# A fused attention and expert kernel: where a batch's last value chunk, its ranks and its query stand in each engine's program

**Trace summary.** How to read it: one execution, slowest core, us unless ns; L and a number is a source line. 1 busy time by engine, 2 the same in 40 slices (tenths; PEclk the granted TensorE clock), 3 DMA queues, 4 the chain that set the end, 5 groups by cost and what they waited for, 6 DMA issues and landing times.

```text
span 232.5 us, 5003 instructions
## 1 busy us (share of the span) xinstructions
PE 181.0 (78%) x1637; PEld 133.0 (57%) x1637; DVE 127.6 (55%) x469; ACT 103.5 (45%) x284; POOL 93.4 (40%) x128
## 2 busy tenths in 40 slices
PE   0479788997979995898686987998977999999000
PEld 0335234544446442564355977888967999998000
DVE  2456733822835366363777377868607556551065
ACT  0330344163061531507442576456654666665071
POOL 1029180084000472006703753377775555555200
PEclk9999889996788999599998899999999999999755
DMA  4799800000000010001113111223232222200194
GB/s 125 261 340 322 241 3 0 3 0 0 3 0 3 16 55 26 0 4 34 48 45 80 60 47 42 75 80 116 82 103 70 67 60 68 67 30 27 36 369 136
DMA packets 22840, 18.26 MB, mean 79 GB/s; under 512 B 2874, under 2 KB 20368, under 8 KB 22815
## 3 DMA queue, kind: packets, MB, share of 16 engines
q1 hardware_dynamic: 19391, 13.19, 19.3%
q0 software_dynamic: 2272, 4.22, 5.2%
q10 hardware_dynamic: 1152, 0.54, 0.9%
HBM read 12.08 MB, written 6.31 MB: 79 GB/s over the span
## 4 chain that ended last, share of the span: by engine, by line
PE 54%; DVE 18%; ACT 9%; issue 7%; DMA 6%; DVEq 1%; ACTq 1%; POOL 0%; POOLq 0%; SPq 0%
PE ring L604 12%; PE ring L616 12%; PE ring L429 6%; PE ring L406 4%; DMA bo<-in_L_xattn_bout_dram 4%; ACT pT L692 4%; PE o_ps L447 3%; PE ring L381 2%; PE ring L473 2%; PE s_ps L451 2%; PE ring L389 2%; DVE mx L875 2%; PE ring L594 2%; DMA yy<-expert_results 2%; ACT hT L775 2%
## 5 line engine op out<-in xcount | busy, mean ns | idle before, releaser
L775 ACT ACTIVATE hT<-ring,w_now 128x128 f32<-128x128 f32 x156 | 44.7, 371 | 26.7 <-PE ring L604 26.7
L1179 POOL DMA_INDIRECT rows_by_expert<-rows,slot x32 | 31.4, 983 | 59.1 <-issue 31.7
L1204 POOL DMA_INDIRECT expert_results<-yt,xg x39 | 39.2, 1005 | 31.7 <-DVE yt L1080 25.6
L604 PE MATMUL ring<-xgT,w_now 128*128 128x128 f32 x312 | 42.5, 280 | 5.3 <-issue 2.9
L616 PE MATMUL ring<-w_now,hT 128*128 128x128 f32 x312 | 41.8, 277 | 1.0 <-ACT hT L775 0.9
L604 PEld LDWEIGHTS ring<-xgT,w_now 128*128 128x128 f32 x312 | 38.7, 195 | 6.2 <-issue 3.3
L616 PEld LDWEIGHTS ring<-w_now,hT 128*128 128x128 f32 x312 | 37.9, 192 | 1.9 <-ACT hT L775 1.8
L692 ACT ACTIVATE pT<-ring 103x1024 f32<-103x1024 f32 (+1 forms) x24 | 23.7, 1020 | 30.1 <-PE ring L433 30.1
L875 DVE TENSOR_REDUCE mx<-ring 128x8 f32<-128x616 f32 x32 | 24.3, 795 | 18.2 <-PE ring L406 18.1
L406 PE MATMUL ring<-kblk,qT 32*128 32x308 f32 x128 | 23.9, 599 | 2.7 <-ACT pT L692 2.0
L429 PE MATMUL ring<-qT,kblk 32*103 32x512 f32 (+1 forms) x96 | 18.9, 685 | 4.6 <-DVE mx L875 3.6
(11 more groups left out here) (138 smaller groups left out, 206.9 us busy)
## 6 DMA issues: line engine op xcount, KB each, us to landing
xg<-rows_by_expert SPq DMA_DIRECT2D x39, 64.5 KB, 1.8
w_sb<-in_L_ffn_W_dram SPq DMA_DIRECT2D x1, 2048.0 KB, 10.1
w_sb<-in_L_ffn_W_dram SPq DMA_DIRECT2D x4, 512.0 KB, 9.5
yy<-expert_results SPq DMA_DIRECT2D x4, 512.0 KB, 5.0
x_sb<-in_x_dram SPq DMA_DIRECT2D x4, 256.0 KB, 10.8
out_dram<-x_sb SPq DMA_DIRECT2D x4, 256.0 KB, 2.3
cst<-in_constants_dram SPq DMA_DIRECT2D x1, 783.0 KB, 9.4
expert_results<-yt,xg POOLq DMA_INDIRECT x39, 2.3
```

What stands on the lines that cost most here:

```text
L604: mm = pe.matmul(up_ps[j % 2][:, k * P:k * P + P], w1_now[:, u, k * P:k * P + P], xgT[:, u, :], start=True, stop=True, skip_group_check=True)
L775: last = act.activation(hT[:, u, k * P:k * P + P], up_ps[j % 2][:, k * P:k * P + P], ACT.Relu, bias=w1_now[:, u, F + k:F + k + 1])
L1179: pool.indirect_dma_start(out=rows_dram, out_offset=bass.IndirectOffsetOnAxis(ap=slot[:, b % 2, k, t:t + 1], axis=0), in_=rows[:, b % 2, k ...
L1204: pool.indirect_dma_start(out=y_dram, out_offset=bass.IndirectOffsetOnAxis(ap=xg[:, r, D:ROWW].bitcast(i32), axis=0), in_=yt[:, r, :], in_ ...
```

**Old kernel.**

| what | measured |
|---|---|
| time, median of 3 runs | 236.92 us |
| the profiled execution: its own time, its span | 234.39 us, 232.5 us |
| PE, DVE, ACT, POOL busy, share of the span | 78%, 55%, 45%, 40% |
| stretch 26 to 47 us (batch 0): PE busy, DVE busy, granted clock | 18.40, 10.79, 0.92 |
| stretch 47 to 76 us (batch 1) | 25.90, 13.91, 0.82 |
| stretch 76 to 104 us (batch 2) | 23.55, 15.02, 0.88 |
| stretch 104 to 124 us (batch 3, without a next one) | 15.35, 12.52, 1.00 |
| stretch 175 to 214 us (experts) | 37.95, 21.39, 1.00 |
| DVE makes the first table of tiles (L969 to L985) | 115.58 to 118.04 us |
| ACT copies the first `mT` / PE's first query of batch 1 | after 26.86 us, 0.60 us / 26.86 us, 1.45 us |

**Reference program.**

```python
# x: (4, 512, 128), ctx: (4, 77, 128)
q = (layernorm(x) @ Wq.T).reshape(B, SQ, 16, 8)
kv = (ctx @ Wkv.T).reshape(B, SKV, 2, 16, 8)
att = softmax(einsum('bxhd,byhd->bhxy', q, k) * 8 ** -0.5)
x = x + tanh(g_xattn) * (einsum('bhxy,byhd->bxhd', att, v) @ Wout.T + bout)
xs = layernorm(x)
weights, sel = top_k(xs @ Wg, 2)            # 8 experts
out = sum_k softmax(weights)_k * (relu(xs @ W1[e_k] + b1[e_k]) @ W2[e_k] + b2[e_k])
x = x + tanh(g_ffn) * out
```

**Change tried.** The third value chunk of batch b now stands behind `turn_max(b + 1)` in PE's program, and the ranks of batch p behind the first two scores of the batch after. `query(n + 1)` is made at the end of a batch's turn (and `query(1)` ahead of the loop). `spread` and `project` move behind two pieces of the next maxima; DVE takes `maxima(n, 2..3)` ahead of the residual, and in the last batch the first counts and table ahead of it. `pv_done` now counts chunks, and the exponentials of chunk c wait for chunk c of the batch before alone.

```diff
--- before.py
+++ after.py
@@ -221,14 +221,16 @@
         block = st.enter_context(nc.Block())
 
         items = [("wqk", 0), ("ctx", 0), ("wvo", 0), ("k", 0), ("xn", 0), ("q", 0), ("b1", 0)]
-        items += [("mx", 0, i) for i in range(4)] + [("v", 0)] + [("mx", 0, i) for i in range(4, 8)] + [("xn", 1)]
+        items += [("mx", 0, i) for i in range(4)] + [("v", 0)] + [("mx", 0, i) for i in range(4, 8)] + [("xn", 1), ("q", 1)]
         for b in range(B):
             n, p = b + 1, b - 1
-            steps = [("mt", b), ("q", n), ("st", b, 0), ("st", b, 1), ("rb", p), ("mx", n, 0), ("mx", n, 1), ("st", b, 2), ("st", b, 3),
-                     ("out", p), ("mx", n, 2), ("mx", n, 3), ("st", b, 4), ("st", b, 5), ("mx", n, 4), ("mx", n, 5), ("v", n), ("xs", p),
-                     ("mx", n, 6), ("mx", n, 7), ("xn", n + 1), ("lg", p), ("rk", p)]
-            items += [s for s in steps if 0 <= s[1] < B and not (b == B - 1 and s[0] in ("xs", "lg", "rk"))]
-        items += [("count", 1), ("tiles", 0)]
+            steps = [("mt", b), ("st", b, 0), ("st", b, 1), ("rk", p - 1), ("mx", n, 0), ("mx", n, 1), ("rb", p), ("st", b, 2), ("st", b, 3),
+                     ("mx", n, 2), ("mx", n, 3), ("out", p), ("st", b, 4), ("st", b, 5), ("mx", n, 4), ("mx", n, 5), ("v", n), ("xs", p),
+                     ("mx", n, 6), ("mx", n, 7), ("xn", n + 1), ("lg", p), ("q", n + 1)]
+            if b == B - 1:
+                steps.insert(4, ("count", 1))
+            items += [s for s in steps if s[0] == "count" or 0 <= s[1] < B and not (b == B - 1 and s[0] in ("xs", "lg"))]
+        items += [("tiles", 0)]
         items += [("xs", B - 2), ("lg", B - 2), ("rk", B - 2), ("count", 2)]
         items += [("rb", B - 1), ("out", B - 1), ("xs", B - 1), ("lg", B - 1), ("rk", B - 1), ("count", 3)]
         BY_ACT = ("wqk", "ctx", "wvo", "xn", "q", "b1", "mt", "st", "rb", "xs")
@@ -451,8 +453,7 @@
                         mm = pe.matmul(s_ps[QD * t:QD * t + QD, 0:P], C("esum")[0:n, c * P + QD * g:c * P + QD * g + QD],
                                        pT[0:n, c, g, t * P:t * P + P], start=c == 0 and g == 0,
                                        stop=c == CH - 1 and g == GROUPS - 1, skip_group_check=True)
-                if c == CH - 1:
-                    mm.then_inc(pv_done, 1)
+                mm.then_inc(pv_done, 1)
 
             def spread(b):
 
@@ -533,6 +534,8 @@
             for i in range(4, 8):
                 max_scores(0, i)
             turn_xn(1)
+            query(1)
+
             def count(b):
 
                 pe.wait_ge(cast_done, b + 1)
@@ -545,22 +548,26 @@
                 n, p = b + 1, b - 1
                 more, after = n < B, p >= 0
                 turn_max(b)
-                if more:
-                    query(n)
+                if after:
+                    weigh(p, 2)
                 scores(b, 0)
                 scores(b, 1)
-                if after:
-                    spread(p)
+                if p >= 1:
+                    rank(p - 1)
                 if more:
                     max_scores(n, 0)
                     max_scores(n, 1)
+                else:
+                    count(1)
+                if after:
+                    spread(p)
                 scores(b, 2)
                 scores(b, 3)
-                if after:
-                    project(p)
                 if more:
                     max_scores(n, 2)
                     max_scores(n, 3)
+                if after:
+                    project(p)
                 weigh(b, 0)
                 scores(b, 4)
                 scores(b, 5)
@@ -568,8 +575,6 @@
                     max_scores(n, 4)
                     max_scores(n, 5)
                     value(n)
-                else:
-                    count(1)
                 if after:
                     turn_xs(p)
                 if more:
@@ -580,9 +585,10 @@
                 weigh(b, 1)
                 if after:
                     logits(p)
-                weigh(b, 2)
-                if after:
-                    rank(p)
+                if n + 1 < B:
+                    query(n + 1)
+            weigh(B - 1, 2)
+            rank(B - 2)
             count(2)
 
             def x_turn(j):
@@ -688,7 +694,7 @@
                 n = CLEN[c]
                 arrived("st", b, i)
                 if b and h == 0:
-                    act.wait_ge(pv_done, b)
+                    act.wait_ge(pv_done, CH * (b - 1) + c + 1)
                 act.activation(pT[0:n, c, HALF * h:HALF * h + HALF, :], banks("st", b, i)[0:n, :, :], ACT.Exp).then_inc(act_read, 1)
 
             def take_recip(b):
@@ -736,12 +742,11 @@
             arrived("b1", 0)
             copy(w1_sb[:, :, F:], bank("b1", 0)[:, 0:E * KF].rearrange("p (e k) -> p e k", k=KF))
             take_xn(1)
+            take_q(1)
             for b in range(B):
                 n, p = b + 1, b - 1
                 more, after = n < B, p >= 0
                 take_max(b)
-                if more:
-                    take_q(n)
                 exps(b, 0)
                 exps(b, 1)
                 if after:
@@ -757,6 +762,7 @@
                     second_rows(p)
                 if n + 1 < B:
                     take_xn(n + 1)
+                    take_q(n + 1)
             def x_copy(j):
 
                 u, _, _ = tile(j)
@@ -889,7 +895,7 @@
 
             def invert(b):
 
-                dve.wait_ge(pv_done, b + 1)
+                dve.wait_ge(pv_done, CH * (b + 1))
                 if b:
                     arrived("rb", b - 1)
                 dve.reciprocal(rsum[:], s_ps[:, 0:P]).then_inc(recip_done, 1)
@@ -1041,25 +1047,33 @@
                 more, after = n < B, p >= 0
                 if after:
                     invert(p)
-                    attend(p)
+                if p >= 1:
+                    place(p - 1)
                 if more:
                     maxima(n, 0)
                     maxima(n, 1)
+                else:
+                    counts(1)
+                if after:
+                    attend(p)
+                if more:
+                    maxima(n, 2)
+                    maxima(n, 3)
+                else:
+                    dve.wait_ge(ld_c, 16)
+                    table(1)
                 if after:
                     residual(p)
                     stats2(p)
                     root2(p)
                 if more:
-                    for i in range(2, 6):
-                        maxima(n, i)
+                    maxima(n, 4)
+                    maxima(n, 5)
                     value_block(n)
                     maxima(n, 6)
                     maxima(n, 7)
                     split(n)
                 else:
-                    dve.wait_ge(ld_c, 16)
-                    counts(1)
-                    table(1)
                     taken(1)
                     dve.wait_ge(ld_e, 16 * (2 + KF))
                     for j in range(U - 2):
@@ -1068,7 +1082,7 @@
                     stats1(3)
                 if after:
                     route(p)
-                    place(p)
+            place(B - 2)
             counts(2)
 
             def result(j, ex):
```

**Outcome.** Run time went up by 2.7%.

The changed kernel took 242.88 us (median of 4 runs, 242.42 to 245.01) against 236.74 before (4 runs, 236.47 to 237.38). The ratio is 1.0273, with a 95% interval of 1.0207 to 1.0338. The forecast was 231.5 us.

A forecast was written before the change was run, and what follows sets the result against it. PE was taken to bound the loop over the batches. Gains of 0.8 + 5 + 2 + 0.5, about 8 us, less 2.5 us for possible new `norm2` waits, gave 231.5 us, range 227.5 to 236.5.

The forecast's parts named there:

- the query of 1.45 us leaves the path: At batch 0, the query leaves the path and ACT's 0.6 us copy of the maxima replaces it, winning 0.8 us.
- gives back: In batch 3, the 2.5 us table ahead of the residual cancels the turn's 1 us gain; perhaps 0.5 us stay.
- 3.6 us of waits for DVE's maxima: Batches 1 and 2: PE's 3.6 us of waits for maxima taken behind `attend` or the residual should go.
- half of 2.9 us for exponentials: Batches 1 and 2: half of PE's 2.9 us of waits for exponentials should go.
- 1 to 3 us of low clock: Slow projection matmuls behind a 1.22 us wait should partly speed up without it, winning 1 to 3 us.
- the step of 5 us: Batches 1 and 2: PE's removed waits for maxima and half of those for exponentials together win about 5 us.
- The turn to batch 3: There the third value chunk fills PE's waits of 0.69 us for `mT` and 0.3 for ranks, 1 us.
- The way to slower that the forecast named: `norm2` waits some 2 us in each of three batches, PE's clock falls behind each, 240 us; slower had chance 0.09.

**Why the prediction was wrong.**

**The main cause: the moved query delays batch 0 and leaves PE at its lower level through it.** The forecast said that the query of 1.45 us leaves the path at batch 0 and 0.8 us is won. This step failed. The query now stands ahead of the maxima's transpose and waits for ACT's copy of the next batch's rows, the transpose waits for the query, and ACT copies the query's result ahead of the maxima's: three in-order steps that had overlapped. From the transposes of the next batch's rows to batch 0's first scores it took 5.05 us in all six traces with the query ahead, and 3.66 and 3.81 us in the two with the query behind that were at the lower level there too. So the place of the query costs 1.2 to 1.4 us of the 2.0 by which batch 0's scores came later in the first pair of traces. The rest is a spell at the higher level from 24 to 27 us, which the trace of the kernel before has and eight of ten traces lack, with the same program on PE up to there.

The larger part is the level. In five traces with the query ahead PE's matmuls kept double length until 39 to 43 us, and batch 1's scores started at 52.7 to 53.7 us. In four with it behind PE was at the higher level from 29 to 31 us on, and they started at 47.9 to 48.8. In a sixth with the query ahead, unused matmuls filled part of PE's two waits of 0.7 us at the start (0.26 and 0.53 us were left): the rise came at 30 us, batch 0 took 18.96 us instead of 23.50, and batch 1's scores came at 49.4. That shows what the level costs in batch 0, with the order of the change. It is one trace, so it supports the reading that these short waits hold the level down, and doesn't prove it. The Trainium skill, page "TensorE: Matmul & The Clock Gate", section "A second HAM failure mode: psum-queue depth-cycling", tells of a kernel in which short idles between groups of matmuls made the clock go back and forth. Here the clock didn't go back and forth but rose late, so no run here shows that case.

By time: with the query's move alone, the old kernel took 243.84 us against 235.82, ratio 1.0348 (1.0260 to 1.0436). Of that loss 4.5 us had come by batch 1's scores in its trace. It also holds 1.9 us of new waits for the maxima's copy, which the third value chunk fills in the full change, so it is more than the query's share in the change. That share is about 5 of the 8.5 us by which the first pair of traces parts up to the experts: 1.2 to 1.4 ahead of batch 0's scores and 3.6 within batch 0. It is called the main cause because it is the only part whose move alone lost time clear of noise.

**The second cause: the table in the last batch.** The forecast saw that the table of 2.5 us now stands ahead of the residual on DVE and said that this "gives back" 1 us. The direction was right and the size was wrong, for want of the clock. Batch 3 up to the first expert matmul grew from 19.96 to 25.15 us. Batch 2's normed rows came 1.9 us later in their turn, PE's wait for them was 4.19 us instead of 2.69, and then 9.4 us of matmuls ran at the lower level. With three unused matmuls in that wait, the rows came as late but batch 3 took 21.12 us: 4.0 us are the level. With the table put back behind the residual the rows came 1.3 us earlier, the wait was 2.85 us and batch 3 took 21.41; the other 0.6 us of the 1.9 are the rest of the new order. In five traces with the table ahead and the wait left open batch 3 took 23.4 to 26.1 us, in four with the table behind 20.0 to 23.6. Later rows by 1.3 to 1.8 us show in each comparison. The larger part depends on whether and how long the level falls: with a wait of 2.7 us it didn't fall in the kernel before and fell in the one with the query moved alone. By time the table's move alone showed no loss (238.57 us against 239.51), so this cause rests on traces.

**Waits of PE in batches 1 and 2: the named ones went, but PE's idle time grew.** The forecast said that 3.6 us of waits for DVE's maxima go, with half of 2.9 us for exponentials, 5 us in all, and 1 to 3 us of low clock with them. The 3.6 us did go, and 1.2 of the 2.9. But the maxima's matmuls now stand ahead of `spread` and `project` in PE's program and need banks that ACT must first read: they wait 7.5 us in 7 places for exponentials, where they had waited 0.2. In sum PE's idle time in the two batches rose from 8.46 us to 9.88, and it was 9.9 in each of seven traces with the new order. So the step of 5 us failed: it priced the waits that a reorder removes and not those that it makes. The two batches took 55.06 us against 57.32 all the same, because PE's busy time fell by 3.7 us with more of it at the higher level: 53.1 to 55.1 us in seven traces with the new order, 57.3 to 59.8 in three with the old. That this part of the forecast came out above its range of 1 to 3 us has no tested reason.

**The turn to batch 3.** The forecast expected 1 us from the third value chunk filling PE's waits for the maxima's copy and for the ranks. Both waits are gone, but batch 2 as a whole took 28.98 us instead of 27.63, at a granted clock of 0.82 instead of 0.88. The way to slower that the forecast named, norm factors that come late in each of three batches and a low clock behind each wait, with 240 us, came true in the last batch alone, and the query's part in the loss was not in it.

**The sum.** In the first pair of traces: 1.99 + 3.60 - 3.61 + 1.35 + 5.19 = 8.5 us later at the first expert matmul (start, batches 0, 1, 2, 3), 8.2 at the end. The medians say 6.1 us (242.88 against 236.74), and in a later set of runs 3.95 (239.77 against 235.82), there with a ratio of 1.0060 (0.9964 to 1.0156). So "slower" is settled for the first set, and the second set doesn't repeat it beyond its noise. How much slower the full change is on a given day stays open, between 1.7 and 2.6% by medians; that the low stretches of the clock differ from run to run is the likely reason. With query and table both put back the kernel took 233.63 us against 235.82, ratio 0.9964 (0.9905 to 1.0023): the two are the whole loss, to within 0.2%. With one alone put back the time was no longer measurably slower than before either (ratio 0.9791, 0.9559 to 1.0023, for the table; 0.9932, 0.9751 to 1.0113, for the query), so which of the two is the larger is read from the traces and not from the times.

**What to carry to other kernels.**

Work that is moved ahead of a wait on an in-order engine leaves the path only if its own inputs are there: look up when they come, and what the engine that reads its result does next. Price each new wait of PE with what the clock may add behind it, from a pair of traces at both levels: here rows that came 1.9 us later cost 5.2 us, and two waits of 0.7 us stood before 13 us of slow matmuls. Where a wait for one engine is removed, ask which buffer the next instruction in order claims, and who still reads it; then compare the engine's idle time as a whole, since the named wait can go while the idle time grows (8.46 to 9.88 us here).

**What the runs showed of the hardware that was not expected.**

- PE can stay at its lower level through nearly unbroken work. In the change, PE was busy for 12.69 of the 12.87 us from 30.23 to 43.10, and its matmuls were slow to the end of it; four of ten traces show this. What ends such a stretch is not shown here.
- The granted-clock column doesn't show the lower level before the first recorded rise: it reads 1.00 there.
- The same wait is followed by different levels: 2.69 us and no fall in the kernel before, 2.71 us and 9.7 us of slow matmuls with the query moved alone, 2.85 us and 3.7 us of slow matmuls in the change with the table put back.
- The two traces of the change agree to 0.3 us in every cut, while the six runs of the second set lie between 234.35 and 245.90 us.
